# Two edge passes of a graph-attention kernel: a row sum moved to GpSimd, one summed list instead of two, and a copy on ScalarE

## The diff under test

In edge pass 0 GpSimd, not VectorE, forms the sum of base and accumulated rows (`place`). The sum is stored to `ulist`, and once that store has landed an accumulating DMA from GpSimd adds the normed rows to it; the separate lists of sums and of normed rows go away. `turn1` and the copy after it are done two columns late instead of one, `multiply1` moves behind the third group of matmuls, the scatter is three columns late instead of two, and the copy of the weights moves from the start of a half into the column before it. In edge pass 1 `us` replaces `xs` and `hs` (one addition instead of two), ScalarE copies the gathered rows to PSUM in place of TensorE, and ScalarE's copy of the finished sum comes within the next half, behind its exponentials.

```diff
 edge_pass0, sync
-                    sp.dma_start(xlist[:, cols, :], fx[:, at, F1:F1 + IN]).then_inc(x_spilled[b], 16)
-                    after(sp, normed, i, K, HALF * (b + 1), mark["sp"])
-                    sp.dma_start(hlist[:, cols, :], h1[:, at, :]).then_inc(h_spilled[b], 16)
+                    sp.dma_start(ulist[:, cols, :], fx[:, at, F1:F1 + IN]).then_inc(x_spilled[b], 16)
 edge_pass0, gpsimd
+            def place(i, k):
+                b = k // HALF
+                after(pool, took, i, BANKS * K, BANKS * (k + 1), mark["pool"])
+                after(pool, normed, i, K, k + 1 - K, mark["pool"])
+                if k % HALF == 0:
+                    after(pool, x_spilled[b], i, 16, 0, mark["pool"])
+                    after(pool, heads_kept[b], i, 16 * HALF, 0, mark["pool"])
+                pool.tensor_tensor(fx[:, k, F1:F1 + IN], rows_d[:, k, IN:2 * IN], out[:, k % 2, :], ALU.add).then_inc(placed, 1)
...
+            def add_normed(i, b):
+                after(pool, x_spilled[b], i, 16, 16, mark["pool"])
+                pool.dma_start(ulist[:, bass.ds((2 * i + b) * HALF, HALF), :], h1[:, b * HALF:(b + 1) * HALF, :],
+                               accum_op=ALU.add).then_inc(h_added[b], 16)
...
                 if k % HALF == HALF - 1:
                     keep_logits(i, k // HALF)
+                    add_normed(i, k // HALF)
...
+                    place(i, k)
                     keep_head(i, k)
                     gather(i + 1, k)
-                    ago(i, k, 2, scatter_late)
+                    ago(i, k, 3, scatter_late)
 edge_pass0, tensor
                     multiply(i, k, 0)
-                    ago(i, k, 2, multiply1)
+                    ago(i, k, 2, turn1)
                     multiply(i, k, 1)
                     turn(i, k + 1) if k < K - 1 else turn(i + 1, 0)
                     multiply(i, k, 2)
+                    ago(i, k, 2, multiply1)
                     multiply(i, k, 3)
-                    ago(i, k, 1, turn1)
 edge_pass0, scalar
                     weigh(i, k)
+                    ago(i, k, 2, copy_turned)
                     ago(i, k, 1, root)
-                    ago(i, k, 2, take_rows)
                     part(i, k + 1) if k < K - 1 else part(i + 1, 0)
                     ago(i, k, 1, norm)
-                    ago(i, k, 1, copy_turned)
+                    ago(i, k, 2, take_rows)
 edge_pass0, vector
             def stats_of(i, k):
+                after(v, placed, i, K, k + 1, mark["dve"])
                 v.bn_stats(LN.stats[:, k % 2, :], fx[:, k, F1:F1 + IN])
...
-                    if k % HALF == 0:
-                        take_weights(i, k // HALF)
...
-                    ago(i, k, 1, place)
                     differ(i, k + 1) if k < K - 1 else differ(i + 1, 0)
                     after(v, weighted, i, K, k + 1, mark["dve"])
+                    after(v, placed, i, K, k - 1, mark["dve"])
...
+                    if k == HALF - 1:
+                        take_weights(i, 1)
+                    if k == K - 1:
+                        take_weights(i + 1, 0)
 edge_pass1, sync
-                    sp.dma_start(xs[:, at, :], xlist[:, cols, :]).then_inc(xh_in[b], 16)
-                    sp.dma_start(hs[:, at, :], hlist[:, cols, :]).then_inc(xh_in[b], 16)
+                    sp.dma_start(us[:, at, :], ulist[:, cols, :]).then_inc(u_in[b], 16)
 edge_pass1, scalar
+            def take_sum(i, b):
+                at = slice(b * HALF, (b + 1) * HALF)
+                after(act, added, i, 2, b + 1, mark["act"])
+                after(act, scattered[b], i, 16 * HALF, 0, mark["act"])
+                act.activation(out[:, at, :].rearrange("p c f -> p (c f)"), high_banks[:, 0:IN * HALF],
+                               ACT.Copy).then_inc(summed, 1)
+
             def half(i, b):
                 at = slice(b * HALF, (b + 1) * HALF)
+                after(act, gathered[b], i, 16 * HALF, 16 * HALF, mark["act"])
+                after(act, timed, i, 2, b, mark["act"])
+                act.activation(low_banks[:, 0:IN * HALF].rearrange("p (c f) -> p c f", f=IN), rows[:, at, 0:IN],
+                               ACT.Copy).then_inc(rowed, 1)
                 after(act, maxed, i, 2, b + 1, mark["act"])
                 act.activation(exps[:, :, :, :], args[:, :, :, :], ACT.Exp).then_inc(exped, 1)
 
+                if b:
+                    take_sum(i, 0)
+                elif not (isinstance(i, int) and i == 0):
+                    take_sum(i - 1, 1)
                 after(act, summed, i, 2, b, mark["act"])
...
-                after(act, added, i, 2, b + 1, mark["act"])
-                after(act, scattered[b], i, 16 * HALF, 0, mark["act"])
-                act.activation(out[:, at, :].rearrange("p c f -> p (c f)"), high_banks[:, 0:IN * HALF],
-                               ACT.Copy).then_inc(summed, 1)
 edge_pass1, tensor
-                after(te, gathered[b], i, 16 * HALF, 16 * HALF, mark["pe"])
-
-                after(te, timed, i, 2, b, mark["pe"])
-                add(low_banks, rows[:, at, 0:IN], start=True, stop=True).then_inc(rowed, 1)
-                after(te, xh_in[b], i, 32, 32, mark["pe"])
+                after(te, u_in[b], i, 16, 16, mark["pe"])
                 after(te, scanned, i, 2, b + 1, mark["pe"])
-                add(high_banks, xs[:, at, :], start=True, stop=False)
-                add(high_banks, hs[:, at, :], start=False, stop=False)
+                add(high_banks, us[:, at, :], start=True, stop=False)
```

More of the change, by code:

```diff
@@ L277, in _ @@
             v.memset(T.low_own[:, LW:], LOW)
+            v.memset(T.keep[:, LW:], 0.0)
             v.wait_ge(constants, 8)
@@ L436, in _ @@
             v.tensor_scalar(T.low_start[:, 0:LW], T.start[:, 0:LW], LOW, None, ALU.mult)
-            v.tensor_scalar(T.keep[:, :], T.start[:, 0:LW], -1.0, 1.0, ALU.mult, ALU.add)
+            v.tensor_scalar(T.keep[:, 0:LW], T.start[:, 0:LW], -1.0, 1.0, ALU.mult, ALU.add)
             v.tensor_scalar(T.low_pad[:, 0:LW], valid[:, :], -LOW, LOW, ALU.mult, ALU.add)
@@ L1187, in __init__, with edge_pass0 @@
         s.by = sb("norm_by", [P, n, 2])
-def edge_pass0(nc, S, T, hx, f1, W0, heads, xlist, hlist, flist):
+def edge_pass0(nc, S, T, hx, f1, W0, heads, ulist, flist):
     H, K, HALF, IN, KC, N = S.H0, EDGE_COLS, EDGE_COLS // 2, S.IN, S.KC, S.N
@@ L1231, in edge_pass0 @@
         scattered = [sem(f"scattered{b}") for b in range(2)]
-        h_spilled = [sem(f"h_spilled{b}") for b in range(2)]
+        h_added = [sem(f"h_added{b}") for b in range(2)]
         x_spilled = [sem(f"x_spilled{b}") for b in range(2)]
@@ L1297, in _ @@
                 held(sp, f_spilled[b], 16 * trips, mark["sp"])
-                held(sp, h_spilled[b], 16 * trips, mark["sp"])
                 held(sp, x_spilled[b], 16 * trips, mark["sp"])
@@ L1368, in body @@
                         list_outs(i, k // HALF)
+                    place(i, k)
                     keep_head(i, k)
                     gather(i + 1, k)
-                    ago(i, k, 2, scatter_late)
+                    ago(i, k, 3, scatter_late)
             looped(nc, pool, trips, body)
             end = end_of(pool)
-            for k in (K - 2, K - 1):
+            for k in range(K - 3, K):
                 scatter_late(end, k)
@@ L1449, in _ @@
             end = end_of(te)
+            turn1(end, K - 2)
             multiply1(end, K - 2)
@@ L1499, in norm @@
                 if k % HALF == 0:
-                    after(act, h_spilled[k // HALF], i, 16, 0, mark["act"])
+                    after(act, h_added[k // HALF], i, 16, 0, mark["act"])
                 by = LN.by[:, k % 2, :]
@@ L1529, in _ @@
             end = end_of(act)
+            copy_turned(end, K - 2)
             root(end, K - 1)
+            norm(end, K - 1)
             take_rows(end, K - 2)
-            norm(end, K - 1)
             copy_turned(end, K - 1)
@@ L1536, in _ @@
             for b in range(2):
-                held(act, h_spilled[b], 16 * trips, mark["act"])
+                held(act, h_added[b], 16 * trips, mark["act"])
             held(act, moments, K * trips + 1, mark["act"])
@@ L1583, in take_weights @@
                 v.drain().then_inc(alphas_in, 1)
-            def place(i, k):
-                after(v, normed, i, K, k + 1 - K, mark["dve"])
-                if k % HALF == 0:
-                    after(v, x_spilled[k // HALF], i, 16, 0, mark["dve"])
-                    after(v, heads_kept[k // HALF], i, 16 * HALF, 0, mark["dve"])
-                v.tensor_tensor(fx[:, k, F1:F1 + IN], rows_d[:, k, IN:2 * IN], out[:, k % 2, :], ALU.add).then_inc(placed, 1)
             def stats_of(i, k):
+                after(v, placed, i, K, k + 1, mark["dve"])
                 v.bn_stats(LN.stats[:, k % 2, :], fx[:, k, F1:F1 + IN])
@@ L1648, in body @@
                     v.drain()
+            take_weights(0, 0)
             differ(0, 0)
@@ L1652, in _ @@
             end = end_of(v)
-            place(end, K - 1)
-            v.drain()
```

(19 more changed lines are left out.)

## What the kernel has to compute

```python
h = jnp.maximum(_layernorm(x), 0.0)
x = x + _L0_gnn_ref(h, edge_index, W, att_src, att_dst, bias)   # 8 heads of 256, mean over heads
h = jnp.maximum(_layernorm(x), 0.0)
x = x + _L1_gnn_ref(h, src, dst, W1, ...)                       # 4 heads of 64; returns out + h

# inside a layer
e = leaky_relu(a_src[src] + a_dst[dst])
ex = exp(e - segment_max(e, dst)[dst])
a = ex / segment_sum(ex, dst)[dst]
out = segment_sum(ft[src] * a[:, :, None], dst)
```

## Where the time went without the edit

| | |
|---|---|
| time, median of 3 | 3668.69 us (3668.2 to 3671.95) |
| the profiled execution | 3665.95 us, span 3664.2 us |
| busy, share of span | PE 78%, VectorE (DVE) 72%, ScalarE (ACT) 39%, GpSimd (POOL) 54% |
| GpSimd sum of 128x1280 in the node pass (L846) | mean 2875 ns |
| GpSimd idle before the 196 stores of heads (L1337) | 392.7 us in all, 361.9 us of it ended by VectorE's sum (L1591) |
| ScalarE factors into the high banks (L1887, 18 in 3150 to 3640 us) | 33.9 us |

### Profiler output for the unedited kernel

How to read it: one execution, slowest core, us unless ns; L and a number is a source line. 1 busy time by engine, 2 the same in 40 slices (tenths; PEclk the granted TensorE clock), 3 DMA queues, 4 the chain that set the end, 5 groups by cost and what they waited for, 6 DMA issues and landing times. The chain is left out here.

```text
span 3664.2 us, 57056 instructions
## 1 busy us (share of the span) xinstructions
PE 2851.3 (78%) x12183; PEld 2082.1 (57%) x12183; DVE 2646.3 (72%) x7393; ACT 1442.0 (39%) x3809; POOL 1987.1 (54%) x2013
## 2 busy tenths in 40 slices
PE   0099999688888109999999999999999366666674
PEld 0078888566667007777777777777777133333332
DVE  7777777799999267777777777777777465656564
ACT  0078888588888003333333333333333112121211
POOL 0055553577777526555555565555555355555554
PEclk9999999899999559999999999999999688788887
DMA  1189998688888114433443344433444354545553
GB/s 58 50 327 353 354 354 309 231 299 300 299 301 284 43 53 123 130 124 112 130 130 127 108 130 132 130 107 127 131 131 112 132 195 165 191 171 183 180 175 85
DMA packets 257110, 648.13 MB, mean 177 GB/s; under 512 B 53181, under 2 KB 161184, under 8 KB 246153
## 3 DMA queue, kind: packets, MB, share of 16 engines
q1 hardware_dynamic: 177848, 475.20, 35.6%
q0 software_dynamic: 79056, 170.82, 16.1%
HBM read 304.87 MB, written 366.47 MB: 183 GB/s over the span
## 5 line engine op out<-in xcount | busy, mean ns | idle before, releaser
L910 PE MATMUL psum<-r,n_hT 128*128 128x272 f32 (+1 forms) x3128 | 857.1, 397 | 56.6 <-ACT n_hT L870 56.6
L1620 DVE SCALAR_TENSOR_TENSOR e_out<-psum,e_wts,e_out 128x256 f32<-128x256 f32 x1372 | 661.1, 482 | 174.3 <-PE psum L1416 62.4
L1416 PE MATMUL psum<-w_high,e_high 128*128 128x512 f32 x1568 | 689.4, 440 | 4.3 <-issue 2.9
L910 PEld LDWEIGHTS psum<-r,n_hT 128*128 128x128 f32 x3128 | 535.9, 191 | 150.7 <-ACT n_hT L870 93.8
L1416 PE MATMUL psum<-w_high,e_low 128*128 128x512 f32 x1568 | 619.1, 395 | 0.0
L1416 PE MATMUL psum<-w_low,e_high 128*128 128x512 f32 x1568 | 618.2, 394 | 0.0
L1337 POOL DMA_INDIRECT heads<-e_fx,e_heads_at x196 | 216.0, 1102 | 392.7 <-DVE e_fx L1591 361.9
L846 POOL TENSOR_TENSOR n_h_base<-n_x,bias_b 128x1280 f32<-128x1280 f32 (+1 forms) x79 | 226.9, 2875 | 295.0 <-DMA hx<-n_h_base 206.3
L1850 POOL DMA_INDIRECT out_dram<-e_out,e_outs x196 | 195.2, 996 | 278.1 <-ACT e_out L1893 226.8
L1815 PE MATMUL psum<-e_xs,ident 128*128 128x512 f32 x224 | 152.5, 849 | 235.4 <-DVE e_acc L2050 235.4
L1416 PEld LDWEIGHTS psum<-w_high,e_low 128*128 128x128 f32 x1568 | 295.0, 188 | 68.5
(11 more groups left out here) (437 smaller groups left out, 5085.6 us busy)
## 6 DMA issues: line engine op xcount, KB each, us to landing
hx<-n_h_base SPq DMA_DIRECT2D x78, 1280.0 KB, 5.7
f<-n_out SPq DMA_DIRECT2D x78, 660.0 KB, 6.2
n_x<-in_x_dram SPq DMA_DIRECT2D x78, 640.0 KB, 4.5
n_x<-hx SPq DMA_DIRECT2D x78, 640.0 KB, 5.1
out_dram<-n_base SPq DMA_DIRECT2D x78, 640.0 KB
xlist<-e_fx SPq DMA_DIRECT2D x28, 896.0 KB, 4.0
hlist<-e_h SPq DMA_DIRECT2D x28, 896.0 KB, 4.6
flist<-e_fx SPq DMA_DIRECT2D x28, 896.0 KB, 4.3
```

The source lines that it names most:

```text
L910: mm = nc.tensor.matmul(s.bank(n), s.hT[:, n % TURNS, k, :], s.R[:, k, :], start=k == 0, stop=k == KC - 1)
L1416: mm = nc.tensor.matmul(T.psum[:, u, :], d[:, k % 2, c, :], w[:, c, u * BANK:(u + 1) * BANK], start=c == 0 and n == 0, stop=c == KC - 1 an ...
L1620: mm = v.scalar_tensor_tensor(out=mine, in0=T.psum[:, h // PER, (h % PER) * S.C0:(h % PER + 1) * S.C0], scalar=w[:, h:h + 1], in1=mine, op ...
```

## Forecast, written ahead of the run

The prediction took edge pass 1 as bound by its ring of scan and TensorE additions, edge pass 0 by TensorE. Its sum was 3668.7 - 162 (pass 1) - 20 (pass 0) = 3487 us, range 3440 to 3545.

## On the chip

Change in run time: -2.6%.

The kernel takes 3575.14 us (median of 4, 3571.14 to 3576.99) against 3668.44 us: ratio 0.9743, 95% interval 0.9726 to 0.9759. It is faster by 93 us, where 182 us were forecast, and the time lies above the range that was given.

What follows compares the result with a forecast made beforehand.

Steps and rivals of the forecast that it cites:

- the shorter ring of edge pass 1: Edge pass 1: two of five TensorE additions leave, ScalarE's copy and factors enter; a half falls from 25.14 to 19.3 us.
- Edge pass 1, forecast -162 us: Edge pass 1: 5.8 us saved in each of 28 halves, 162 us; at 20.5 us a half, 130.
- Two terms: Edge pass 1: the half before at 25.14 us, and the half after at 19.3 us with a first addition of 4.5.
- the feared case: Edge pass 1: shorter bursts leave TensorE at 1.2 GHz, three additions about 19 us, kernel about 3730 us; slower 0.05.
- Edge pass 0, forecast -20 us: Edge pass 0: TensorE is the bound; at most 58 us over 196 columns can be had, 20 us counted.
- the step that priced the sum on GpSimd: Edge pass 0: the sum costs GpSimd 0.6 to 0.7 us, inside the 2.0 us it idles per column.
- The step behind it: Edge pass 0: later transposes of normed rows remove TensorE's wait for ScalarE; part of the 20 us saved.

## Afterwards

### Why the prediction was wrong about edge pass 0 and near for edge pass 1

The kernel went from 3668.4 to 3575.1 us, ratio 0.9743 (0.9726 to 0.9759), because edge pass 1 won 147 us and edge pass 0 gave back 53. Of the 88 us by which the forecast of 182 us was too high, 73 lie in edge pass 0 and 15 in edge pass 1. The main cause of the gain is the shorter ring of edge pass 1: a half takes 20.41 us instead of 25.86, over 27 intervals. The main cause of the loss is that GpSimd forms the sum of base and accumulated rows, for which VectorE must wait: with that sum alone put back on VectorE, and its two waits gone, the kernel took 3501.3 us (ratio 0.9541, interval 0.9525 to 0.9557), 73.8 us less.

**Edge pass 1, forecast -162 us, measured -147: right in its mechanism.** The forecast said that two of five additions by the identity on TensorE would leave the ring, that ScalarE's copy of the sum and its factors would enter it, and that GpSimd would come near it without setting the pace. The trace after shows that ring, with VectorE waiting 3.3 to 3.5 us for ScalarE's factors. With the gathered rows brought back to TensorE alone, the kernel took 3645.5 us, 70.3 us more, so the move to ScalarE was worth 2.62 us of the 5.45 us a half.

Two terms were mis-sized, both by one reading. The half after was put at 19.3 us and takes 20.41, mostly since the first addition behind the scan was put at 4.5 us and takes 5.64 on average (5.70 from 3317.54 to 3323.24), against 3.0 for each later one. And the 25.14 us of the half before were read from one half, whose first addition took 4.52 us. That was one of the short ones: before, the first addition took 4.5 to 4.9 us in 12 of 27 halves and 5.6 to 6.1 in the other 15, 5.26 on average, and the mean half was 25.86 us. The two errors go the same way and partly cancel in the difference, so that a half won 5.45 us where 5.8 were forecast is in part luck.

What the first addition costs goes with the clock that TensorE was granted. In the half of before that was read, the granted clock was 0.50 (1.2 of 2.4 GHz) from the start of the additions at 3406.24 to 3409 us and 1.00 from 3410; in the half after, it was 0.50 from 3317.54 to 3322 us and 1.00 from 3323. TensorE had been idle for 8.39 and 8.58 us ahead of them. Over the pass the mean fell from 0.83 to 0.75. So the feared case came for the first addition of a burst, which now runs almost wholly at the lower level, and not for whole bursts: the later additions still take 3.0 us.

**Edge pass 0, forecast -20 us, measured +53: wrong, in the step that priced the sum on GpSimd.** That step held the length of GpSimd's sum (0.6 to 0.7 us estimated, 0.72 to 0.88 in ordinary columns) against GpSimd's own idle time of 2.0 us a column and found room. But GpSimd's time was not what mattered. The step also took VectorE's relief as a gain, put what VectorE pays to wait for GpSimd at nothing, and took TensorE, busy 288 of 300 us, as the only bound. A ring through VectorE (first matmuls, ScalarE's weighted copy, five heads, the low part, the next column's first matmuls) was nearly as long as TensorE's work. TensorE's idle time in the pass rose from 54.2 to 104.4 us with the change, and was 33.5 us with the sum back on VectorE; ahead of a column's first matmuls, where VectorE's low part ends it, it was 4.3, 105.2 and 34.4 us.

- *What was moved was free where it stood.* On VectorE the sum fell into the time in which VectorE waited for ScalarE's weighted copy. With the sum back there VectorE still waits 0.33 us for that copy.
- *What the move added stands in the ring.* VectorE got two waits for a sum that it no longer forms. With the sum on VectorE and those two waits put in, long met, the kernel took 3548.5 us, 47.3 us more than without them, and the commonest time from one column to the next went from 7.20 to 7.41 us. With the sum on GpSimd and one of the waits taken away the kernel took 3550.5 us, 24.6 us less than with both, and that time went from 7.41 to 7.30. A wait as this kernel writes it, with its register value and its counting increment, costs VectorE about 0.11 us in such a column although the semaphore has long reached the value; the runs do not part the wait from the increment. The Trainium skill (Advanced Engine Details and Errata, Network/Comms) puts reading a semaphore's value from a sequencer at 50 to 100 ns; the measured 0.11 us lies just above that, and no run here shows whether such a read is what it pays for.
- *Three columns of a trip come late.* GpSimd copies lists or issues the accumulating store ahead of the sum; then the sum runs when VectorE wants to go on, and VectorE's step to the new accumulated row stretches from 0.48 us to as much as 1.22. With the sum put ahead of these items in GpSimd's order the kernel took 3550.6 us, 24.5 us less, and of 196 such steps 2 instead of 38 were longer than 0.9 us. The step reads two tiles of SBUF and so does GpSimd's sum. The step begun at 2113.06 us ended at 2114.26, 0.29 us after the sum (2112.89 to 2113.97), and all 38 ended 0.28 to 0.29 us after theirs. The Trainium skill (SBUF — State Buffer, Who interferes with whom) says that a VectorE instruction with two SBUF inputs contends with a GpSimd instruction that reads SBUF, and that this contention is an exclusive lock. The trace agrees in that each of these steps outlasts the sum; but what is left of a step after the sum, 0.29 us, is less than its whole 0.48.

47.3 and 24.5 us make up 71.8 of the 73.8 us, though they were measured on different kernels. They meet from the other side too: with the sum on GpSimd and first in its order the kernel took 3550.6 us, and with the sum on VectorE and the two waits 3548.5.

The forecast's 20 us for this pass were for the later transposes and the sum leaving VectorE together. With the sum back on VectorE, edge pass 0 took 1426.6 us instead of 1448.1, 21.5 less; that the number is so near is in part luck. The step behind it held: the transposes' wait for ScalarE's normed rows fell from 54.2 us to 8.3 there. But 30.6 us of idle time came up ahead of the first matmuls, ended by VectorE's low part, which the forecast did not have. With the order of TensorE and ScalarE put back, and the sum on GpSimd, the kernel took 3589.9 us, 14.8 more than the changed one.

What stays open: why the granted clock rises later in some bursts of edge pass 1 than in others; what the moved copy of the sum is worth there while ScalarE copies the rows, as no run undid it alone; and why the three late columns of edge pass 0 still take 7.7 to 7.8 us with the sum ahead.

### What to carry to other kernels

A step moved off a busy engine helps only if it stood in that engine's critical chain; look first at whether the engine still waits right after it. Count the waits that the move puts into that chain as work of the chain, at every repetition, even where they will always be met, and drop those that another wait already covers. Where two engines feed each other in order, place the item that the other engine waits for ahead of housekeeping in the queue.

### What the runs showed of the hardware that was not expected

A met wait on VectorE, with its counting increment, costs about 0.11 us where VectorE's chain sets the pace: two of them cost 47.3 us over the 196 columns, 0.24 us a column on average. A 128x256 VectorE step with two SBUF inputs that takes 0.48 us otherwise took 0.91 to 1.22 us in the 38 columns in which GpSimd's sum ran beside it for 0.6 us or more, and 0.48 to 0.50 in the 15 in which only the sum's last 0.1 to 0.2 us fell into it. GpSimd's own next indirect store, which waits for its sum, mostly starts 0.88 to 0.90 us after that has ended (2205.78 to 2206.67), where 0.30 us lie between its other indirect transfers in a row. TensorE's first addition after some 8.5 us of idle time took 4.5 to 6.1 us, and the same addition later in the burst 3.0.
